# A fused attention and FFN kernel: the two scores of a step placed half a step apart, and GELU of a row tile in two visits

### What does this kernel compute?

```python
def bitlinear(x, w, b):
    xq = act_quant(rmsnorm(x))         # rows scaled to -128..127
    wq = weight_quant(w)               # -1, 0, 1 times one scale
    return jnp.einsum('bsd,fd->bsf', xq, wq) + b

def attn(x):
    q, k, v = (x @ Wq.T), (x @ Wk.T), (x @ Wv.T)      # 16 heads
    q = q * cos_emb - jnp.roll(q, 1, axis=-1) * sin_emb
    k = k * cos_emb - jnp.roll(k, 1, axis=-1) * sin_emb
    scores = jnp.einsum('bhqd,bhkd->bhqk', q, k) / math.sqrt(hd)
    ctx = jnp.einsum('bhqk,bhkd->bhqd', softmax(scores), v)
    return merge_heads(ctx) @ Wo.T

def ffn(x):
    h = gelu(bitlinear(x, w1, b1))
    return bitlinear(h, w2, b2)

x = x + attn(layernorm(x))
x = x + ffn(layernorm(x))
```

### Which lines change?

In every step the program of TensorE now takes the second score of the step first, then the values and sums, then some of the step's FFN units (`lead`), then the first score of the next step, then the rest of the units. Steps before 128, which have no units, had this order already. GELU of a row tile (4096 wide) is no longer done in one visit after all eight f1 products but in two visits of 2048, after four products each; in ScalarE's order a visit now stands between the two Exps of a step rather than ahead of them. The plan has 4.1 units a step instead of 5.0, a wo unit counts 0.85 instead of 1, and the extra units in a step with a GELU visit are 11 twice instead of 26 once. The statistics, quantization and transposes of a tile follow the new visits.

```diff
-RATE = 5.0
+RATE = 4.1
 SHIFT = 3.6
-BURST = 26
+WO_COST = 0.85
+BURST = 11
...
+    def lead(self, step):
+        gap = 0 if step % (NKT // 2) == 1 else 3
+        return max(self.ops[step] - gap, 0) // 2
...
         for t in range(t0, t0 + 4):
-            self.rows_in(t, 0, 8)
-            g = self.step + 1
-            self.gelu[t], self.rms[t] = g, g + 6
+            self.rows_in(t, 0, 4)
+            g = self.gelu[(t, 0)] = self.step + 1
+            self.not_before(g)
+            self.free = BURST
+            self.rows_in(t, 4, 8)
+            g = self.gelu[(t, 1)] = self.step + 1
+            self.rms[t] = g + 5
             self.not_before(g)
             if t:
                 self.free = BURST
                 self.rows_out(t - 1)
-            self.not_before(g + 10)
+            self.rms2[t] = max(self.rms[t] + 2, self.step + 1)
+            self.not_before(g + 9)
...
 # TensorE, in each step p
-                if p > STEPS:
-                    score(2 * p)
-                if p != STEPS:
-                    score(2 * p + 1)
+                score(2 * p + 1)
                 for it in its:
                     values(it)
                 for it in its[::2]:
                     sums(it)
-                if p < STEPS:
+                lead = PLAN.lead(p)
+                for _ in range(lead):
+                    next(units)
+                if p < NSTEP - 1:
                     score(2 * p + 2)
-                if p == STEPS - 1:
-                    score(2 * p + 3)
-                for _ in range(PLAN.burst[p] + PLAN.ops[p]):
+                for _ in range(PLAN.burst[p] + PLAN.ops[p] - lead):
                     next(units)
...
 # ScalarE
-            def gelu(t):
-                for hf in range(2):
-                    e.wait_ge(*DONE[SLOT[("f1", t, 4 * hf + 3)]])
-                    hh = hs(t, hf * 2048, 2048)
-                    e.activation(hh, hh, AF.Gelu).then_inc(SM["aGE"], 1)
+            def gelu(t, hf):
+                e.wait_ge(*DONE[SLOT[("f1", t, 4 * hf + 3)]])
+                hh = hs(t, hf * 2048, 2048)
+                e.activation(hh, hh, AF.Gelu).then_inc(SM["aGE"], 1)
...
-                        if p == PLAN.gelu[t]:
-                            gelu(t)
                         if p == PLAN.rms[t]:
                             rms_chain(t)
+                if p >= STEPS and it % 2:
+                    for t in range(NTT - 4):
+                        for hf in range(2):
+                            if p == PLAN.gelu[(t, hf)]:
+                                gelu(t, hf)
...
 # VectorE
-                    if p == PLAN.gelu[t] + 1:
+                    if p == PLAN.gelu[(t, 0)] + 1:
                         h_stats(t, 0)
-                    if p == PLAN.gelu[t] + 2:
+                    if p == PLAN.gelu[(t, 1)] + 1:
                         h_stats(t, 1)
                         h_sums(t)
                     if p == PLAN.rms[t]:
                         quant_rows(t)
-                    if p == PLAN.rms[t] + 2:
+                    if p == PLAN.rms2[t]:
                         quant2(t, 2)
                         quant2(t, 3)
```

More of the change, by code:

```diff
@@ L52, in __init__ @@
         self.burst = [0] * NSTEP
-        self.ln, self.gelu, self.rms = {}, {}, {}
+        self.ln, self.gelu, self.rms, self.rms2 = {}, {}, {}, {}
         self.step, self.credit, self.free = STEPS, 0.0, 0
@@ L97, in wo @@
         for hf in range(2):
-            self.new_slot("wo", t, hf, 8, 1.0)
+            self.new_slot("wo", t, hf, 8, WO_COST)
     def one_block(self, fb):
@@ L117, in one_block @@
                 self.rows_out(t - 1)
-            self.not_before(g + 10)
-        assert self.rms[t0 + 3] + 3 < (fb + 2) * STEPS, self.rms
+            self.rms2[t] = max(self.rms[t] + 2, self.step + 1)
+            self.not_before(g + 9)
+        assert self.rms2[t0 + 3] + 1 < (fb + 2) * STEPS, self.rms2
     def last_block(self):
@@ L880, in _ @@
                 for t in range(LATE):
-                    if p == PLAN.gelu[t] and t % 4 < 3:
+                    if p == PLAN.gelu[(t, 1)] and t % 4 < 3:
                         flip1(t + 1)
@@ L885, in _ @@
                         flip2(t, 1)
-                    if p == PLAN.rms[t] + 2:
+                    if p == PLAN.rms2[t]:
                         flip2(t, 2)
                         flip2(t, 3)
-                    if p == PLAN.rms[t] + 3 and t % 4 == 3:
+                    if p == PLAN.rms2[t] + 1 and t % 4 == 3:
                         load_wo(t // 4 + 1)
@@ L1195, in _ @@
             for t in TAIL:
-                gelu(t)
+                gelu(t, 0)
+                gelu(t, 1)
                 for q in range(4):
```

### Where does the old version spend its time?

The page is one execution under the profiler, slowest core; times in us unless marked ns, Lnnn a source line. Parts: engine busy times, 40 slices in busy tenths (PEclk is TensorE's granted clock), DMA queues, the critical chain, the costliest instruction groups (busy, mean ns, idle before and its releaser), DMA issues.

```text
span 1840.3 us, 44782 instructions; the slowest of 8 cores (1820.5 to 1840.3 us)
## 1 busy us (share of the span) xinstructions
PE 1510.6 (82%) x17050; PEld 596.9 (32%) x17050; DVE 1014.0 (55%) x1469; ACT 1350.7 (73%) x1460; POOL 221.4 (12%) x189
## 2 busy tenths in 40 slices
PE   4887894777775487998978989998889998976997
PEld 2343341222221132333323333333233333322453
DVE  6355451678769655546536366455264466436652
ACT  2454563999998368888996878879878888890543
POOL 3433540121111100000000000000000000000010
PEclk9999897999999698999999999999999999997999
DMA  9876765987885513133262122234211332140000
GB/s 215 256 222 195 219 184 191 305 275 272 198 266 176 192 51 78 56 91 85 68 206 56 56 85 58 89 85 122 104 56 56 90 85 82 59 127 1 13 24 24
DMA packets 137134, 233.23 MB, mean 127 GB/s; under 512 B 70144, under 2 KB 98944, under 8 KB 128416
## 3 DMA queue, kind: packets, MB, share of 16 engines
q1 hardware_dynamic: 105392, 125.39, 22.7%
q0 software_dynamic: 23472, 75.60, 14.1%
q10 hardware_dynamic: 8064, 29.36, 5.5%
HBM read 191.63 MB, written 31.46 MB: 121 GB/s over the span
## 4 chain that ended last, share of the span: by engine, by line
PE 40%; ACT 21%; SPq 13%; issue 8%; DVE 8%; DMA 4%; DVEq 4%; ACTq 1%; POOL 0%; POOLq 0%
ACT Et L1190 19%; PE PS L1032 13%; SPq L308 9%; PE PS L949 8%; PE PS L973 8%; PE PS L1029 7%; SPq L315 4%; PE PS L983 3%; DVEq L1257 2%; DVE wgt L1258 1%; ACT h L1165 1%; DMA h<-w2T 1%; DVE hm L1336 1%; DMA wk_b<-wkE 1%; ACT L1190 1%
## 5 line engine op out<-in xcount | busy, mean ns | idle before, releaser
L1190 ACT ACTIVATE Et<-PS,negG 128x1024 bf16<-128x1024 f32 x1024 | 1061.7, 1145 | 172.9 <-PE PS L952 171.4
L949 PE MATMUL PS<-Qp,Kp 64*128 64x512 bf16 x1024 | 372.2, 387 | 191.1 <-ACT Et L1190 166.0
L952 PE MATMUL PS<-Qp,Kp 64*128 64x512 bf16 x1024 | 378.2, 393 | 0.0
L973 PE MATMUL PS<-Et,Vp 128*32 128x512 bf16 x4096 | 320.9, 395 | 19.8 <-DVEq L1221 19.0
L949 PEld LDWEIGHTS PS<-Qp,Kp 64*128 64x128 bf16 x1024 | 90.8, 93 | 521.7 <-issue 513.7
L983 PE MATMUL PS<-Et,ones_b 128*32 128x512 bf16 x2048 | 200.8, 390 | 0.0
L1032 PE MATMUL PS<-w1q,q1f 128*32 128x512 fp8e4 x3072 | 196.9, 384 | 0.7 <-DVE h L1396 0.6
L1396 DVE SCALAR_TENSOR_TENSOR h<-PS,c1o,b1b 128x512 f32<-128x512 f32 x112 | 82.9, 744 | 204.0 <-PE PS L1032 194.6
L1032 PE MATMUL PS<-w2q,q2f 128*32 128x512 fp8e4 x3072 | 182.5, 381 | 0.0
L660 PE MATMUL PS<-wv_b,zT 128*128 128x512 bf16 x512 | 125.7, 392 | 11.0 <-DMA wv_b<-wvT 6.7
L383 POOL TENSOR_SCALAR zb<-xs,mv,rs 128x1024 bf16<-128x1024 f32 x28 | 105.8, 3779 | 151.4 <-ACT rs L507 137.9
(11 more groups left out here) (149 smaller groups left out, 1670.7 us busy)
## 6 DMA issues: line engine op xcount, KB each, us to landing
h<-w2T POOLq DMA_DIRECT2D x64, 512.0 KB, 5.6
Kp<-kscr SPq DMA_DIRECT2D x31, 1024.0 KB, 5.0
Vp<-vscr SPq DMA_DIRECT2D x31, 1024.0 KB, 6.1
w1a<-w1T ACTq DMA_DIRECT2D x32, 512.0 KB, 7.4
h<-w1T POOLq DMA_DIRECT2D x32, 512.0 KB, 6.5
xs<-x_tm ACTq DMA_DIRECT2D x24, 512.0 KB, 6.6
kscr<-kcs SPq DMA_DIRECT2D x64, 128.0 KB
vscr<-vst SPq DMA_DIRECT2D x64, 128.0 KB, 5.9
```

The lines of the kernel that those rows point to most:

```text
L949: e.matmul(Sp[it % 2][:, 0:512], K[0:64, j * 128:(j + 1) * 128], Q[0:64, :], start=True, stop=True, tile_position=(0, 0), skip_group_check ...
L952: e.matmul(Sp[it % 2][:, 512:1024], K[64:128, j * 128:(j + 1) * 128], Q[64:128, :], start=True, stop=True, tile_position=(64, 0), skip_gro ...
L973: e.matmul(cV(b)[32 * r:32 * r + 32, :], Vp[b % 2][:, j, 32 * r:32 * r + 32], E[:, 512 * (r // 2):512 * (r // 2) + 512], start=(j == 0), s ...
L1190: e.activation(Et[it % NE][:], Sp[it % 2], AF.Exp, bias=negG[:, m:m + 1], scale=SCALE).then_inc(SM["aEX"], 1)
```

### What were the times without the change?

| what | value |
|---|---|
| time, median of 3 runs | 1909.46 us (1860.4 to 1927.7) |
| time of the profiled execution | 1841.89 us |
| span of its slowest core | 1840.3 us (cores: 1820.5 to 1840.3) |
| TensorE busy | 1510.6 us, 82% of the span |
| ScalarE busy | 1350.7 us, 73% |
| VectorE busy | 1014.0 us, 55% |
| chain that ended last, by engine | TensorE 40%, ScalarE 21%, SyncE's DMA queue 13%, issue 8%, VectorE 8% |

### Did it help?

Run time went up by 2.2%.

The changed kernel is slower: 1897.7 us (median of 4 runs, 1891.31 to 1970.11) against 1884.93 us for the kernel before in the same runs (1844.85 to 1927.7). The highest, 1970.11 us, is an execution in which four cores had a granted clock of only 0.84 to 0.85; the ratio leaves such executions of either kernel out, so that it sets 1883.33 (a fifth run) to 1898.9 us against 1844.85 and 1860.4 us and is larger than that of the two medians. It is 1.0215, with a 95% interval of 1.0109 to 1.0322: slower is clear, more than 2% slower is not.

What follows compares the result with a forecast made beforehand. ScalarE and TensorE were taken to wait for each other in turn where attention and FFN overlap. From 1875 us, 97 us regained less 31 us of table loads, net about 66 us, gave 1809 us, range 1762 to 1862.

Steps and rivals of the forecast that it cites:

- The price of the table loads, 31 us: On ScalarE, GELU of 12 row tiles in 24 visits instead of 12; two 1283 ns loads per extra visit, 31 us.
- The gain of 97 us, 70% of ScalarE's waits: Where attention and FFN overlap, ScalarE's idle ahead of Exp, 139 us for 768 Exps; about 70% back, 97 us.
- The evidence from the first 128 steps: Steps without FFN already ran the new order; ScalarE was busy 99.83 of 100 us there.
- the risk: With FFN, TensorE is nearly full (93.96 of 100 us); only half recovered leaves under 2% gain; within 2% 0.21.
- half of the 139 us: ScalarE's idle ahead of Exp, 118.2 us for 654 Exps, scaled to the 768 of the attention and FFN stretch.
- The even plan: 4.1 units a step spread the same units over formerly empty steps, evening TensorE's load; no separate size given.
- The slower case that the prediction named: VectorE's statistics of the first GELU half delay FFN1 evacuation; TensorE's waits eat all regained; 1906 us; slower 0.07.

### Why was the prediction wrong?

The main cause is the second GELU visit of each row tile. With the change complete but GELU in one visit, the part of the kernel from the first output-projection unit to the last Exp took 1040.8 us; with two visits 1071.4 us. With the scores together and the rest of the change in place, the second visit cost 33.8 us (1031.6 to 1065.4). The kernel before took 1031.8 us there, so the visits are three quarters of the loss of 39.6 us. The other 9 us go with the order of the scores. The difference of 30.6 us is close to what 12 more visits need for loading ScalarE's table twice each, 12 x 2 x 1.283 = 30.8 us. That the two agree so closely is in part chance: loads put into the kernel before, 33.2 us of work with the small Exps that force them, cost 42.5 us there.

This is a visit in the changed kernel (core 2): on ScalarE load, GELU, load, and the Exps again; on TensorE the wait of the first score behind it.

```profile
1056.45 1.28 ACT L1173 ACT_TABLE_LOAD   x1 [0.66 <-DVE h L1408]
1057.74 1.91 ACT L1173 ACTIVATE h<-h 128x2048 f32<-128x2048 f32 x1
1059.67 1.28 ACT L1201 ACT_TABLE_LOAD   x1
1060.96 6.39 ACT L1201 ACTIVATE Et<-PS,negG 128x1024 bf16<-128x1024 f32 x6
1062.22 0.37 PE L960 MATMUL PS<-Qp,Kp 64*128 64x512 bf16 x1 [1.75 <-ACT Et L1201]
```

TensorE has run out of units during the visit. On this core, between 640 and 1640 us, it waits 1.75 us or more behind every visit; with the change complete but GELU in one visit (burst of 26 units instead of two of 11) it does not wait (over 0.15 us) behind 9 of 12 (core 1). Around the visits TensorE's waits for Exp come to 51 us in the changed kernel and to 8 with one visit (medians of the cores). So the length of the bursts may have a part in the loss, and this rival to the loads as such is open: two visits with bursts long enough to cover them were not tried.

Point by point:

- **The price of the table loads, 31 us: right.** The loads took 30.8 us as foreseen, and they are paid in full although ScalarE waits for scores for 86 us of 1000 elsewhere (core 1). Putting as many loads into the kernel before, with only a small Exp between the two halves of each GELU to force them, made it slower by a factor of 1.022 (interval 1.0137 to 1.0304). ScalarE's waits for scores were no reserve there: they come out of a loop between two engines, and with 33.2 us more work on ScalarE they did not shrink (164 us before, 170 then, from the first output-projection unit to the last Exp, medians of the cores).
- **The gain of 97 us, 70% of ScalarE's waits: wrong, and this is the step that failed.** The prediction took the waits of Exp as a loss that a better order gives back. The order alone, put into the kernel before, made it slower: ratio 1.0123 (1.0058 to 1.0189). With the new plan and one visit it was 1.0026 (0.9987 to 1.0066), which is no difference clear of noise; the part from the first output-projection unit to the last Exp grew by 9 us over that with the plan alone. There is no gain in the order at either rate of units. ScalarE's waits did shrink, by 38 us instead of 97, and the time went elsewhere (below).
- **What stands in place of the gain: TensorE pays for the order.** Score matmuls run in two row tiles (64x128 each), all the others of these steps in four column tiles (128x32 each), and each change of tiling costs 0.11 us. Two scores apart need four changes a step, two together only two. TensorE then needs 2.38 us for a step of four units (products of 128x512 for the output projection or the FFN) with no wait in it, as much as a four-unit step takes with the scores together (4.76 us for two), waits included. For five units it is 2.60 us against a mean of 2.49. Moving only the values between the scores of the kernel before, which adds the two changes and leaves the units alone, cost a factor of 1.0155 (1.0102 to 1.0208). From the first output-projection unit to the last Exp that is 18 us (1031.8 to 1050.1), 1.0% of the kernel; what the ratio shows beyond it lies outside this part.
- **The evidence from the first 128 steps was misread.** There the new order kept ScalarE 99.83 of 100 us busy, but TensorE had no FFN units in these steps and was 74% busy, so its extra changes fell into its idle time. In a late stretch of steps with FFN units it was 94% busy. This, which the prediction itself named as the risk, was the sign that an order that costs TensorE time would not pay. (By the prediction's own sum, half of the 139 us less the loads would have left 38 us, 2.06% of 1875 and not under 2%.)
- **The even plan (4.1 units a step instead of 5), expected to help: worth nothing.** With the plan alone the ratio was 0.999 (0.995 to 1.003).
- **Where the waits of Exp went.** Exp on core 1 between 640 and 1640 us, in the kernel before and in the changed one:

```profile
L1190 ACT ACTIVATE Et<-PS,negG 128x1024 bf16<-128x1024 f32 x733 | 766.6, 1122 | 125.3 <-PE PS L952 123.8
...
L1201 ACT ACTIVATE Et<-PS,negG 128x1024 bf16<-128x1024 f32 x705 | 760.2, 1119 | 85.9 <-PE PS L963 82.6 <-issue 1.2
```

Per Exp the wait fell from 125.3/733 = 0.171 to 85.9/705 = 0.122 us, 38 us for the 768 Exps. But the busy time of an Exp grew from 766.6/733 = 1.046 to 760.2/705 = 1.078 us, 25 us for the 768, as two Exps in turn take 2.20 us where a pair took 2.12. The loads add 31 us, and the visits' wait for VectorE to empty the last bank of the first FFN product 18 us. Together that is +36 of the 39.6 us.

- **The slower case that the prediction named** was near in size and wrong in cause. Its outcome, nothing regained and the 31 us of loads left over, is about what was measured (39.6 us). But its reason, VectorE's statistics delaying the emptying of the first FFN product's banks (f1), is not what happened to TensorE: it waited only 0.4 us for these in 900 us. A relative of it was there: ScalarE waited 18 us ahead of its GELU visits. With one visit it waited 12 us for VectorE at another place, ahead of the row statistics, so by the difference about 6 of the 30.6 us can come from this; it was not separated by a run.

The order of the scores and the visits do not add up: the order cost 20 us with the old plan, 9 with the new plan and one visit, 6 with the new plan and two visits. The step times account for it only in part (at four units both orders take 2.38 us, at five the new one 0.11 us more), and the rest is open.

### What carries over to other kernels?

Before a reordering is credited with the waits that it breaks up, write down what one period costs the engine that would then be the limit, changes of tiling included; where that is as long as the period with its waits, the waits are worth nothing. Splitting one visit to another activation table into two adds two loads; here they were paid in full, whatever ScalarE's waits said, and TensorE ran out of work behind each visit. So look also at whether the work set aside for the other engine still covers the longer or added visits. And an order that works in a stage with a free engine says nothing of a stage where that engine is full.

### What did the runs show of the hardware?

- A change between matmuls in two row tiles (64x128) and in four column tiles (128x32) costs TensorE 0.11 us: four matmuls of the sums are followed after 0.21 us by others of the same tiling, after 0.32 us by a score. The Trainium skill, page "TensorEngine Tiling (Array Packing)", section Tiling Modes, says that changing the tiling mode drains the engine. The trace agrees that such a change costs time, and puts 0.11 us on it.
- A table load took 1283 ns in every group here. It began 0.02 us after the GELU ahead of it, and the next Exp 0.01 us after its end. The Trainium skill, page "ScalarE: Activation LUTs", section What ACT_TABLE_LOAD costs, gives the same 1283 ns and adds a drain of about 1380 ns to each switch. The traces here show no such drain, and the 30.6 us for 24 loads leave no room for it either.
- Two Exps that follow each other at once took 2.12 us, two with their scores half a step apart 2.20 us (one alone 1.12).
